# Both axes: k and v projected token-major, v spread by DMA, scores in four 32-row tiles, new orders

## The chip, the cores and the metric

The kernel runs on one core of one Trainium2 chip. The metric is the device time of one execution in microseconds (us). PE stands for TensorE, DVE for VectorE, ACT for ScalarE, POOL for GpSimd and SP for SyncE, whose queue issues all DMAs here.

## The reference

The input x is 32 images of 16x16 positions with 256 channels. Two residual blocks follow each other, each on a group norm over 32 groups:

```
x = x + window_attention(group_norm(x))     # L0: 8x8 windows, shifted by 4, 16 heads of 16,
                                            #     q and k normed, position bias, mask, softmax, bias bv and bo
x = x + axial_attention(group_norm(x))      # L1: 16 heads of 16, no softmax
# axial_attention, for the columns (axis 0) and for the rows (axis 1), sequences of 16 positions:
#   dots = (q k^T) * d**-0.5 ; out = dots v ; out @ w_out ; the two axes are added
```

Since the axial attention has no softmax, the kernel forms k^T v (16x16 for each sequence and head, called gram) and multiplies q by it.

## The kernel before

All arithmetic that counts is done in two float16 halves: each operand is split in a high part (rounded by ACT) and a low part (the rest, subtracted by POOL or DVE), and each product takes three passes (`PASSES`: high x high, low x high, high x low). Norms, softmax sums and probabilities x v stay in float32. Channels lie on the partitions, positions along the free axis; `HALF` = 512 elements is one image of 256 channels (two groups `g` of 128 x 256 positions).

Images go through a software pipeline. Each engine has a list of calls in its function `step(k)`, written out by hand, and `over_steps` runs it for k = 0, 1, 2, ...; `there(k - j)` names the image that a call works on, so in one step PE works on image k (transposes in, group norm 0, q and k of the window block), k-1 (window block), k-2 (k, v, q of the axial block and one gram), k-3 (the other gram, gram x q) and k-4 (output projection, transposes out). Nothing but the order of these calls and semaphores ties the engines together: `reach(engine, semaphore, image)` waits until the named step of that image is done, and `edge` is the same wait, written only for the first and last eight images, since in between another wait implies it. The eight banks of the accumulator memory (PSUM) are given out by a table of constants (`QK_BANK` and so on), and each bank is used by several steps in turn.

The steps that the change touches, for one image:

- `window_norms` (L466): two float32 matmuls of 512 columns against a 128x128 matrix of ones for each head. ACT then takes logarithm (`norm_logarithms`, L839) and reciprocal root, DVE scales (`scale_qk`), ACT rounds (`qk_high`), POOL forms the low part (`qk_low`), and DVE masks k (`mask_k`, L1176) into four copies `k_four`.
- `scores` (L511): 96 matmuls, each on 64 rows (two row tiles of the array), 128 weight columns and 64 moving columns; `add_bias` (DVE) and `probabilities` (ACT) follow, then `window_den`, `window_pv`.
- `window_v` (L484) and `spread_v` (DVE, L1149): v of the window block, moved from PSUM with its bias into a block-diagonal tile `v_diag`, in four instructions.
- `axial_kv`: k and v of the axial block, channels on partitions (24 matmuls of 256 columns for each axis, in helper line L433). DVE turns 32x32 blocks out of PSUM (`turn`, L1108), ACT rounds (`kv_high`, L792), POOL forms the low part (`kv_low`, helper line L949), four DMAs spread k into the block-diagonal `k_wide` (L384), DVE widens v (`widen_v`, L1116).
- `gram_matmuls` (L620): 48 matmuls for each axis, 128x128 weights, 64 moving columns. ACT (`gram_high`, L803) and DVE (`gram_low`) split the result, eight DMAs spread it (L376), `axial_out` (L643, L644) multiplies q by it in 64 matmuls.
- `group_means` (L712): two small float32 matmuls; DVE forms the variance (`group_var`, L1081 to L1087), POOL the power -1/2 (`rstd`, L954).
- `axial_y` (L660) and `result_rows` (L677): the output projection and the transposes out; `image_channels` (L693): the transposes in.

## Time and profile before

| | |
|---|---|
| median of 3 runs | 1037.58 us (1032.95 to 1038.25) |
| the profiled execution | 1042.8 us, span 1041.0 us |
| mean granted TensorE clock | 0.973 |
| PE matmul, busy | 963.9 us (93% of the span) |
| PE weight loads, busy | 831.5 us (80%) |
| DVE | 849.4 us (82%) |
| ACT | 612.0 us (59%) |
| POOL | 458.9 us (44%) |
| the DMA queue of SP | 31.7% of 16 engines |
| the chain that ended last | PE 84%, SP's queue 4%, DVE 4% |

Busy time of PE counts overlapping matmuls once. As matmuls are pipelined, what a phase of PE costs is read here from the start of its first matmul to the start of the next phase's first, not from its own duration. A row that says "idle before" tells how long the engine stood still ahead of it and who ended that.

### The profile page before, as it was taken

What the parts mean: (1) busy time and instruction counts of PE and PEld (TensorE: products, weight loads), DVE (VectorE), ACT (ScalarE), POOL (GpSimd) and SP (SyncE); (2) the same over time, 40 slices, a digit from 0 to 9 for tenths busy, and PEclk for the clock granted to TensorE, in tenths of its full rate; (3) what the DMA queues carried; (4) which work ended last, traced back from release to release, by engine and by line L of the source; (5) the groups of instructions that cost most, each with busy time, mean ns of one, the idle gap of its engine ahead of it and who ended that gap; (6) DMA issues with size and microseconds to landing.
All of it is one profiled execution on the core that took longest, in us unless ns stands there. A gap on an engine that the chain in (4) does not pass through costs nothing.

```text
span 1041.0 us, 42676 instructions
## 1 busy us (share of the span) xinstructions
PE 963.9 (93%) x18068; PEld 831.5 (80%) x18068; DVE 849.4 (82%) x1684; ACT 612.0 (59%) x881; POOL 458.9 (44%) x329
## 2 busy tenths in 40 slices
PE   2468999999999999999999999999999999999874
PEld 2347888888888988888888988888888888888763
DVE  3658898888888988888889988888888988888831
ACT  2335566666665666656666666656666666666531
POOL 5123554444445444545455544545455444454420
PEclk9879999999999999999999999999999999999976
DMA  5102323333333333333333333333333333333322
GB/s 165 40 1 43 48 44 55 44 56 56 61 62 58 54 48 52 56 58 59 64 60 59 58 48 46 58 59 57 64 60 57 54 48 50 58 49 50 53 46 48
DMA packets 432673, 57.38 MB, mean 55 GB/s; under 512 B 413268, under 2 KB 431974, under 8 KB 432486
## 3 DMA queue, kind: packets, MB, share of 16 engines
q1 hardware_dynamic: 432486, 54.65, 31.7%
q8 instruction: 146, 2.39, 1.0%
q14 instruction: 41, 0.34, 0.1%
HBM read 12.63 MB, written 8.40 MB: 20 GB/s over the span
## 4 chain that ended last, share of the span: by engine, by line
PE 84%; SPq 4%; DVE 4%; issue 3%; ACT 2%; DMA 2%; POOL 1%; POOLq 0%; DVEq 0%; ACTq 0%
PE ps L433 35%; PE ps L620 8%; PE ps L660 7%; PE ps L643 6%; PE ps L511 5%; PE ps L466 4%; PE ps L484 3%; PE ps L644 3%; PE ps L544 3%; PE ps L526 3%; PE ps L712 2%; SPq L376 2%; PE ps L677 2%; PE ps L693 1%; DMA gram_wide<-gram 1%
## 5 line engine op out<-in xcount | busy, mean ns | idle before, releaser
L949 POOL TENSOR_TENSOR kv<-kv,kv 128x1024 f16<-128x1024 f32 x64 | 152.4, 2381 | 153.4 <-ACT kv L792 153.4
L792 ACT ACTIVATE kv<-kv 128x1024 f16<-128x1024 f32 x64 | 88.0, 1375 | 115.5 <-DVE kv L1108 115.5
L433 PE MATMUL ps<-xn,w_k 128*128 128x256 f16 x1152 | 147.3, 279 | 4.3 <-issue 4.0
L433 PE MATMUL ps<-xn,w_q 128*128 128x256 f16 x1152 | 142.9, 274 | 7.2 <-issue 7.2
L949 POOL TENSOR_TENSOR xn<-xn,xn 128x512 f16<-128x512 f32 x64 | 74.7, 1167 | 163.5 <-ACT xn L822 163.5
L620 PEld LDWEIGHTS ps<-v_wide,k_wide 128*128 128x128 f16 x3072 | 101.7, 98 | 32.7 <-issue 23.1
L433 PEld LDWEIGHTS ps<-xn,w_q 128*128 128x128 f16 x1152 | 110.9, 98 | 20.7 <-issue 7.7
L433 PEld LDWEIGHTS ps<-xn,w_k 128*128 128x128 f16 x1152 | 110.2, 100 | 20.9 <-issue 4.8
L954 POOL TENSOR_TENSOR stat<-stat,small 128x2 f32<-128x2 f32 x64 | 44.1, 689 | 184.3 <-DVE stat L1087 184.3
L643 PE MATMUL ps<-q,gram_wide 128*128 128x32 f16 x2048 | 111.3, 177 | 11.1 <-DMA gram_wide<-gram 11.1
L643 PEld LDWEIGHTS ps<-q,gram_wide 128*128 128x128 f16 x2048 | 108.5, 97 | 13.9 <-DMA gram_wide<-gram 13.2
L620 PE MATMUL ps<-v_wide,k_wide 128*128 128x64 f16 x3072 | 107.4, 195 | 10.6 <-DMA k_wide<-kv 5.8
L644 PE MATMUL ps<-q,gram_wide 128*128 128x16 f16 x2048 | 110.6, 169 | 0.0
L1191 DVE RECIPROCAL den_inv<-ps 128x512 f32<-128x512 f32 x32 | 107.3, 3352 | 2.9 <-PE ps L526 2.9
L644 PEld LDWEIGHTS ps<-q,gram_wide 128*128 128x128 f16 x2048 | 106.1, 97 | 0.6
L1129 DVE SCALAR_TENSOR_TENSOR gram<-ps,gram 128x1024 f16<-128x1024 f32 x64 | 85.0, 1328 | 23.7 <-ACT gram L803 22.7
L1108 DVE STREAM_TRANSPOSE kv<-ps 128x1024 f32<-128x1024 f32 x64 | 80.0, 1250 | 19.4 <-PE ps L433 19.4
L433 PE MATMUL ps<-xn,w_v 128*128 128x256 f16 x768 | 95.8, 275 | 0.0
L660 PE MATMUL ps<-o,w_o 128*128 128x256 f16 x768 | 92.0, 278 | 3.5 <-POOL o L949 3.5
L803 ACT ACTIVATE gram<-ps 128x1024 f16<-128x1024 f32 x64 | 83.6, 1306 | 13.1 <-PE ps L620 12.5
L660 PEld LDWEIGHTS ps<-o,w_o 128*128 128x128 f16 x768 | 76.6, 100 | 13.6 <-issue 3.6
L433 PEld LDWEIGHTS ps<-xn,w_v 128*128 128x128 f16 x768 | 76.0, 99 | 9.8
(110 smaller groups left out, 1918.2 us busy)
## 6 DMA issues: line engine op xcount, KB each, us to landing
k_wide<-kv SPq DMA_DIRECT2D x256, 64.0 KB, 2.3
gram_wide<-gram SPq DMA_DIRECT2D x512, 32.0 KB, 2.4
x_in<-x SPq DMA_DIRECT2D x32, 128.0 KB, 2.6
x_in<-x SPq DMA_DIRECT2D x64, 64.0 KB, 2.6
out<-y_out SPq DMA_DIRECT2D x32, 128.0 KB, 2.0
out<-y_out SPq DMA_DIRECT2D x64, 64.0 KB, 2.3
probs<-L_conv_w_qkv SPq DMA_DIRECT2D x1, 768.0 KB, 6.7
x<-L_conv_w_qkv SPq DMA_DIRECT2D x1, 768.0 KB, 8.4
```

The costliest lines, as they stand in the source:

```text
L433: last = pe.matmul(dst, w[:, wp, c, m * P:m * P + P], act[:, xp, c * TOK:(c + 1) * TOK], start=(n == 0), stop=(n == 5))
L511: last = pe.matmul(ps[:, S_BANK[g] + t, at:at + N], k_four[rows, kp, g, w, 2 * q:2 * q + 2].rearrange("p h n -> p (h n)"), qk[rows, 0, qp, ...
L620: last = pe.matmul(dst, k_wide[a][:, s, :, :, kp].rearrange("p q e -> p (q e)"), v_wide[a][:, s, :, :, vp].rearrange("p q e -> p (q e)"), ...
L643: pe.matmul(dst.rearrange("p (t i) -> p t i", t=2), high, q1[a][:, :, cols], start=True, stop=False)
L644: last = pe.matmul(dst[:, 0:SEQ], low, q1[a][:, 0, cols], start=False, stop=True)
L660: last = pe.matmul(ps[:, Y_BANK, g * TOK:(g + 1) * TOK], w_l1[a]["o"][:, wp, c2, g * P:(g + 1) * P], o1[a][:, xp, c2 * TOK:(c2 + 1) * TOK] ...
L792: act.activation(halves(kv[a][:], 0), kv32[a][:].rearrange("p t n -> p (t n)"), ACT.Copy).then_inc(kv_hi[a], 1)
L803: act.activation(gram_half(a, 0), ps[:, G_BANK[a]:G_BANK[a] + 2, :].rearrange("p b n -> p (b n)"), ACT.Copy, scale=GS / (WS * WS)).then_in ...
L949: return pool.tensor_tensor(dst, whole, high, ALU.subtract)
L1108: dve.transpose(dst, src).then_inc(kv_turned[a], 1)
L1129: dve.scalar_tensor_tensor(gram_half(a, 1), ps[:, G_BANK[a]:G_BANK[a] + 2, :].rearrange("p b n -> p (b n)"), GS / (WS * WS), gram_half(a, ...
L1191: dve.reciprocal(den_inv[:], ps[:, DEN_BANK, :]).then_inc(den_inverted, 1)
```

## The change

- The axial k and v are projected with positions on the partitions (`axial_kv`: 12 matmuls of 512 columns for each axis, xn stationary, weights moving). For axis 0 the positions have to come in column order, so a second rounded copy of the normed image, `xn_turned`, is made (`turned_high` on ACT, `turned_low` on POOL), and `axial_q(0)` reads it too. DVE's `turn` and `widen_v` go; ACT reads PSUM twice for each axis, once rounded (`token_high`) and once whole (`token_copy`); POOL forms the low part (`token_low`).
- Now v, not k, is spread, by eight DMAs for each axis (`spread_v_rows`, both halves in one, runs of 256 elements) in place of four. The gram is 48 matmuls of 32 weight columns and 256 moving columns, in four column tiles.
- `scores` is 96 matmuls on 32 rows (four row tiles, each into a bank of its own), and `mask_k` writes two copies in place of four. `window_norms` and `group_means` are cut into four 32x32 tiles on the diagonal of the array.
- `spread_v` of the window block moves from DVE to ACT, four activations; bv goes through Wo into `bo_col` once at the start.
- Every bank is given out anew, and every engine's `step` has a new order; an image now takes seven steps (k to k-6) in place of five.

```diff
-k_four = sb("k_four", [P, 2, G, NW, 4, N], F16)
...
-kv = [sb(f"kv_{a}", [P, 2, G * BLOCKS, 32, 2], F16) for a in range(2)]
-k_wide = [sb(f"k_wide{a}", [P, G * BLOCKS, 4, 32, 2], F16) for a in range(2)]
-v_wide_both = sb("v_wide", [P, 2, G * BLOCKS, 2, 32, 2], F16)
-v_wide = [v_wide_both[:, a] for a in range(2)]
-gram = [sb(f"gram{a}", [P, G * SEQ, 2, DH, 2], F16) for a in range(2)]
+kv = [sb(f"kv_{a}", [P, 2, 2, 2 * D], F16) for a in range(2)]
+v_wide = [sb(f"v_wide{a}", [P, 8, 2, 2, D], F16) for a in range(2)]
+xn_turned = sb("xn_turned", [P, 2, HALF], F16)
+gram_both = sb("gram", [P, 2, G * SEQ, 2, DH, 2], F16)
...
-QK_BANK, NORM_BANK, V_BANK, DEN_BANK, PV_BANK, Z_BANK = 0, 4, 5, 1, 3, 7
-S_BANK, KV_BANK, Q_BANK = (6, 0), (3, 3), (5, 2)
-G_BANK, O_BANK, GM_BANK = (4, 6), (0, 6), (2, 3)
-Y_BANK, YT_BANK, XT_BANK = 2, 5, 3
+LATE = 4
+QK_BANK, NORM_BANK, V_BANK, DEN_BANK, PV_BANK, Z_BANK = 3, 5, 3, 3, 4, 7
+S_BANK, KV_BANK, Q_BANK = (0, 5), (5, 5), (2, 7)
+G_BANK, O_BANK, GM_BANK = (3, 0), (0, 6), (1, 5)
...
-    def spread_k(a, img):
+    def spread_v_rows(a, img):
         reach(sp, kv_lo[a], img)
-        for q in range(4):
-            rows = slice(32 * q, 32 * q + 32)
-            sp.dma_start(k_wide[a][rows, :, q].rearrange("p x c t -> p x (c t)"),
-                         kv[a][rows, 0].rearrange("p x c t -> p x (c t)")).then_inc(k_spread[a], 16)
+        for s in range(8):
+            rows = slice(SEQ * s, SEQ * s + SEQ)
+            sp.dma_start(v_wide[a][rows, s].rearrange("p l t n -> p (l t) n"),
+                         kv[a][rows, :, :, D:2 * D].rearrange("p l t n -> p (l t) n")).then_inc(v_spread[a], 16)
...
-            last = pe.matmul(ps[:, NORM_BANK + t, :], head16[:], qk_sq[:, t, :], start=True, stop=True)
+            for q in range(4):
+                rows = slice(32 * q, 32 * q + 32)
+                last = pe.matmul(ps[rows, NORM_BANK + t, :], head16[rows, rows], qk_sq[rows, t, :],
+                                 start=True, stop=True)
...
             for w in range(NW):
                 cols = slice(w * N, (w + 1) * N)
+                at = g * TOK + w * N
                 for n, (kp, qp) in enumerate(PASSES):
-                    for t in range(2):
-                        rows = slice(64 * t, 64 * t + 64)
-                        at = q * TOK + w * N
-                        last = pe.matmul(ps[:, S_BANK[g] + t, at:at + N],
-                                         k_four[rows, kp, g, w, 2 * q:2 * q + 2].rearrange("p h n -> p (h n)"),
+                    for q in range(4):
+                        rows = slice(32 * q, 32 * q + 32)
+                        last = pe.matmul(ps[:, S_BANK[q // 2] + q % 2, at:at + N],
+                                         k_two[rows, kp, g, w].rearrange("p h n -> p (h n)"),
                                          qk[rows, 0, qp, g, cols], start=(n == 0), stop=(n == 2))
-        last.then_inc(scores_done[g], 1)
+        last.then_inc(scores_done, 1)
...
-            for g in range(G):
-                last = project(ps[:, KV_BANK[a] + t, g * TOK:(g + 1) * TOK], w_l1[a][m], xn[1], g)
+            reach(pe, kv_copied[0], img)
+            edge(pe, biased[1], earlier(img, -1))
+        for t in range(2):
+            n = 0
+            for c in range(2):
+                for wp, xp in PASSES:
+                    last = pe.matmul(ps[:, KV_BANK[a] + t, :], src[:, xp, c * TOK + t * P:c * TOK + t * P + P],
+                                     w_l1[a]["kv"][:, wp, c, :], start=(n == 0), stop=(n == 5))
...
-        for s in range(G * BLOCKS):
-            dst = ps[:, G_BANK[a] + s // 8, (s % 8) * 64:(s % 8) * 64 + 64]
-            for n, (kp, vp) in enumerate(PASSES):
-                last = pe.matmul(dst, k_wide[a][:, s, :, :, kp].rearrange("p q e -> p (q e)"),
-                                 v_wide[a][:, s, :, :, vp].rearrange("p q e -> p (q e)"),
-                                 start=(n == 0), stop=(n == 2))
...
+        for g in range(G):
+            for t in range(2):
+                for n, (kp, vp) in enumerate(PASSES):
+                    for q in range(4):
+                        own = slice(g * P + 32 * q, g * P + 32 * q + 32)
+                        dst = ps[32 * q:32 * q + 32, G_BANK[a] + g, t * TOK:(t + 1) * TOK]
+                        last = pe.matmul(dst.rearrange("p (s e) -> p s e", e=32), kv[a][:, kp, t, own],
...
-            last = pe.matmul(ps[:, GM_BANK[layer], 0:6].rearrange("p (g v) -> p g v", v=3), group8[:],
-                             halves[:, :, h, :], start=(h == 0), stop=(h == 1))
+            for q in range(4):
+                rows = slice(32 * q, 32 * q + 32)
+                last = pe.matmul(ps[rows, GM_BANK[layer], 0:6].rearrange("p (g v) -> p g v", v=3),
+                                 group8[rows, rows], halves[rows, :, h, :], start=(h == 0), stop=(h == 1))
...
-    def kv_high(a, img):
-        reach(act, kv_turned[a], img)
-        reach(act, k_spread[a], previous(img), 64)
-        reach(act, v_widened[a], previous(img))
-        act.activation(halves(kv[a][:], 0), kv32[a][:].rearrange("p t n -> p (t n)"), ACT.Copy).then_inc(kv_hi[a], 1)
+    def token_high(a, img):
+        reach(act, kv1_proj[a], img)
+        reach(act, v_spread[a], previous(img), 128)
+        reach(act, gram_done[a], previous(img))
+        act.activation(kv[a][:, 0], ps[:, KV_BANK[a]:KV_BANK[a] + 2, :], ACT.Copy).then_inc(kv_hi[a], 1)
+    def token_copy(a, img):
+        reach(act, kv1_proj[a], img)
+        reach(act, kv_lo[a], previous(img))
+        act.activation(kv32[a][:], ps[:, KV_BANK[a]:KV_BANK[a] + 2, :], ACT.Copy).then_inc(kv_copied[a], 1)
+    def turned_high(img):
+        reach(act, gn_small[1], img, GN_STEPS)
+        reach(act, kv1_proj[0], previous(img))
+        reach(act, q1_proj[0], previous(img))
+        act.activation(in_seq(xn_turned[:, 0, :]), along(xn32[1][:], 0), ACT.Copy).then_inc(turned_hi, 1)
...
+    def spread_v(img):
+        reach(act, v_proj, img)
+        reach(act, pv_done, previous(img))
+        if is_first(img):
+            act.wait_ge(zeroed, 1)
+        for half in range(2):
+            rows = slice(64 * half, 64 * half + 64)
+            src = ps[rows, V_BANK, :].rearrange("p (a b d) -> p a b d", b=2, d=DH)
+            for b in range(2):
+                dst = v_diag[64 * b:64 * b + 64, half].rearrange("p t a d -> p (t a) d")
+                last = act.activation(dst[:, :, DH * b:DH * b + DH], src[:, :, b, :], ACT.Copy, scale=1.0 / WS)
+        last.then_inc(v_ready, 1)
...
-    def kv_low(a, img):
+    def token_low(a, img):
         reach(pool, kv_hi[a], img)
+        reach(pool, kv_copied[a], img)
         reach(pool, gram_done[a], previous(img))
-        low(halves(kv[a][:], 1), kv32[a][:].rearrange("p t n -> p (t n)"), halves(kv[a][:], 0)).then_inc(kv_lo[a], 1)
+        reach(pool, v_spread[a], previous(img), 128)
+        low(kv[a][:, 1], kv32[a][:], kv[a][:, 0]).then_inc(kv_lo[a], 1)
+    def turned_low(img):
+        reach(pool, turned_hi, img)
+        low(in_seq(xn_turned[:, 1, :]), along(xn32[1][:], 0), in_seq(xn_turned[:, 0, :])).then_inc(turned_lo, 1)
...
-    def turn(a, img):
...
-    def widen_v(a, img):
...
-    def spread_v(img):
...
-        for h in range(4):
-            last = dve.tensor_scalar(dst[:, :, :, h, :], src, four_mask[:, h:h + 1], None, ALU.mult)
+        dst = k_two[:].rearrange("p t g w h n -> p t (g w) h n")
+        for h in range(2):
```

Two of the new orders, in a step of the middle. TensorE, from probabilities x v of before (`window_pv`) to the output projection (`axial_y`). The names: `x32` and so on count equal matmuls, `xn0` and `xn1` are the normed images of the two blocks, `w1_q` is a weight of axis 1. Before:

```order
L544 MATMUL ps<-probs,v_diag 32x64 x32
L620 MATMUL ps<-v_wide,k_wide0 128x64 x48
L433 MATMUL ps<-xn0,w_q 128x256 x12
L433 MATMUL ps<-xn0,w_k 128x256 x12
L433 MATMUL ps<-o,w_o 128x256 x12
L693 MATMUL ps<-ident,x_in 128x128 x4
L466 MATMUL ps<-qk_sq,head16 128x512 x2
L620 MATMUL ps<-v_wide,k_wide1 128x64 x48
L712 MATMUL ps<-stat1,group8 128x6 x2
L484 MATMUL ps<-w_v,xn0 128x256 x12
L660 MATMUL ps<-o1_0,w0_o 128x256 x6
```

TensorE in the changed kernel, from the scores to the output projection of the window block:

```order
L523 MATMUL ps<-qk,k_two 128x64 x96
L652 MATMUL ps<-v_wide0,kv_0 32x256 x48
L443 MATMUL ps<-xn1,w1_q 128x256 x12
L747 MATMUL ps<-stat0,group8 32x6 x8
L611 MATMUL ps<-w0_kv,xn_turned 128x512 x12
L538 MATMUL ps<-probs,small 32x256 x8
L554 MATMUL ps<-probs,v_diag 32x64 x32
L652 MATMUL ps<-v_wide1,kv_1 32x256 x48
L611 MATMUL ps<-w1_kv,xn1 128x512 x12
L443 MATMUL ps<-xn0,w_q 128x256 x12
L443 MATMUL ps<-xn0,w_k 128x256 x12
L443 MATMUL ps<-o,w_o 128x256 x12
```

The three matmul groups in column tiles (sums, probabilities x v, one gram) now stand together, k/v projection closes the step, and the square norms come after `window_qk`, `window_out` and `result_rows`.

GpSimd, one step of before, from the second block's `rstd` on (`stat1`; `kv_0` and `kv_1` are the two axes, `qk` is `qk_low`):

```order
L954 TENSOR_TENSOR stat1<-stat1,small 128x2
L949 TENSOR_TENSOR xn1<-xn32_1,xn1 128x512
L949 TENSOR_TENSOR qk<-qk32,qk 128x2x512
L949 TENSOR_TENSOR kv_0<-kv32_0,kv_0 128x1024
L954 TENSOR_TENSOR stat0<-stat0,small 128x2
L949 TENSOR_TENSOR xn0<-xn32_0,xn0 128x512
L949 TENSOR_TENSOR kv_1<-kv32_1,kv_1 128x1024
L949 TENSOR_TENSOR o<-o32,o 128x512
L949 TENSOR_TENSOR o1_0<-o1_32_0,o1_0 128x512
L949 TENSOR_TENSOR o1_1<-o1_32_1,o1_1 128x512
```

and one step of the changed kernel, from `token_low` of axis 0 on:

```order
L1019 TENSOR_TENSOR kv_0<-kv32_0,kv_0 128x1024
L1024 TENSOR_TENSOR stat1<-stat1,small 128x2
L1019 TENSOR_TENSOR kv_1<-kv32_1,kv_1 128x1024
L1019 TENSOR_TENSOR qk<-qk32,qk 128x2x512
L1019 TENSOR_TENSOR xn_turned<-xn32_1,xn_turned 128x512
L1024 TENSOR_TENSOR stat0<-stat0,small 128x2
L1019 TENSOR_TENSOR xn1<-xn32_1,xn1 128x512
L1019 TENSOR_TENSOR o1_0<-o1_32_0,o1_0 128x512
L1019 TENSOR_TENSOR xn0<-xn32_0,xn0 128x512
L1019 TENSOR_TENSOR o1_1<-o1_32_1,o1_1 128x512
L1019 TENSOR_TENSOR o<-o32,o 128x512
```

`qk_low` stood behind `rstd` and one half-size subtraction; now it stands behind `rstd` of the second block and the whole `token_low` of axis 1.

## Rows read from the trace of the kernel before

**Rows 1.** By stretch: us; PE, PEld, DVE, ACT, POOL busy; granted clock; DMA.
```profile
0.00:186.74 186.74, 139.62 (x2312) 114.87 (x2313) 132.69 (x284) 90.45 (x136) 72.19 (x53) 0.93 0.28 57
186.74:923.67 736.93, 731.92 (x14102) 637.77 (x14101) 648.88 (x1275) 470.58 (x675) 349.61 (x250) 1.00 0.34 56
505.65:534.75 29.10, 29.10 (x569) 25.48 (x565) 25.95 (x52) 18.77 (x27) 14.01 (x12) 1.00 0.34 56
923.67:1041.00 117.33, 92.41 (x1658) 78.91 (x1656) 67.81 (x125) 50.93 (x70) 37.10 (x27) 0.87 0.30 47
```

**Rows 2.** PE's timeline in one step: start us, us, what.
```profile
505.65 1.10 PE L544 MATMUL ps<-probs,v_diag 128*32 128x64 f32 x64
506.68 1.63 PE L620 MATMUL ps<-v_wide,k_wide 128*128 128x64 f16 x48
...
512.08 0.60 PE L693 MATMUL ps<-ident,x_in 128*128 128x128 f32 x4
512.51 1.88 PE L466 MATMUL ps<-qk_sq,head 128*128 128x512 f32 x4
514.23 1.61 PE L620 MATMUL ps<-v_wide,k_wide 128*128 128x64 f16 x48
515.68 0.59 PE L712 MATMUL ps<-stat,group 128*128 128x6 f32 x4
516.13 1.47 PE L484 MATMUL ps<-w_v,xn 128*128 128x256 f16 x12
517.43 2.78 PE L660 MATMUL ps<-o,w_o 128*128 128x256 f16 x24
520.05 0.18 PE L643 MATMUL ps<-q,gram_wide 128*128 128x32 f16 x1
...
521.66 1.47 PE L433 MATMUL ps<-xn,w_k 128*128 128x256 f16 x12
...
526.03 1.57 PE L511 MATMUL ps<-qk,k_four 64*128 64x64 f16 x96
527.54 1.48 PE L433 MATMUL ps<-xn,w_k 128*128 128x256 f16 x12
```

**Rows 3.** DVE's groups that go or shrink: count, then busy us, mean ns.
```profile
L1108 DVE STREAM_TRANSPOSE kv<-ps 128x1024 f32<-128x1024 f32 x64 | 80.0, 1250 | 19.4 <-PE ps L433 19.4
L1116 DVE TENSOR_SCALAR v_wide<-kv,small 128x1024 f16<-128x1024 f16 x128 | 57.1, 488 | 6.0 <-POOL kv L949 3.1
L1149 DVE SCALAR_TENSOR_TENSOR v_diag<-ps,bv_rows 64x256 f32<-64x256 f32 x128 | 53.8, 420 | 1.3
L1176 DVE TENSOR_SCALAR k_four<-qk,small 128x1024 f16<-128x1024 f16 x128 | 53.4, 486 | 4.3 <-POOL qk L949 4.3
```

**Rows 4.** ACT's groups that price what it gains.
```profile
L803 ACT ACTIVATE gram<-ps 128x1024 f16<-128x1024 f32 x64 | 83.6, 1306 | 13.1 <-PE ps L620 12.5
L839 ACT ACTIVATE qk_sq<-ps,small 128x1024 f32<-128x1024 f32 x32 | 36.1, 1130 | 2.5 <-PE ps L466 2.5
L834 ACT ACTIVATE qk_sq<-ps 128x1024 f32<-128x1024 f32 x32 | 32.7, 1023 | 27.6 <-PE ps L433 27.6
L880 ACT ACTIVATE x_t<-ps 128x256 f32<-128x256 f32 x32 | 12.3, 384 | 28.6 <-DVE x L1205 26.6 <-PE ps L693 2.0
```

**Rows 5.** POOL's timeline in the same step.
```profile
517.14 0.69 POOL L954 TENSOR_TENSOR stat<-stat,small 128x2 f32<-128x2 f32 x1 [4.96 <-DVE stat L1087]
...
521.29 2.14 POOL L949 TENSOR_TENSOR qk<-qk 128x1024 f16<-128x1024 f32 x1
...
527.89 2.37 POOL L949 TENSOR_TENSOR kv<-kv,kv 128x1024 f16<-128x1024 f32 x1 [4.46 <-ACT kv L792]
```

**Rows 6.** DVE's timeline: first and last instruction of one `group_var`.
```profile
516.31 0.16 DVE L1081 COPY stat<-ps 128x4 f32<-128x4 f32 x1
...
516.89 0.17 DVE L1087 TENSOR_SCALAR stat<-stat 128x2 f32<-128x2 f32 x1
```

**Rows 7.** SP's queue, one DMA issue of a spread: ns min/median/max.
```profile
L376 SPq DMA_DIRECT2D gram_wide<-gram x512: 585/632/2058, 96.3 to 1022.4; - x171
```

More of the change, by code:

```diff
@@ L269, in build, with place @@
         table = sb("table", [HEADS, 3, REL * REL])
+        def place(pair):
+            return 2 * (pair % 4) + pair // 4
         def windows(ap):
@@ L402, in step @@
                     load_image(img)
-            over_steps(step, 8)
+                for img in there(k - 5):
+                    spread_gram(0, img)
+                    spread_gram(1, img)
+            over_steps(step, 10)
             for b in range(2):
@@ L526, in window_den @@
                     last = pe.matmul(ps[32 * q:32 * q + 32, DEN_BANK, g * TOK:(g + 1) * TOK], ones_pair,
-                                     probs[:, pair, :], start=True, stop=True)
+                                     probs[:, place(pair), :], start=True, stop=True)
                 last.then_inc(den_done, 1)
@@ new lines, in gram_matmuls @@
+                    edge(pe, biased[0], earlier(img, -2))
+                for g in range(G):
+                    for t in range(2):
[4 more added lines that the diff above has]
+                                last = pe.matmul(dst.rearrange("p (s e) -> p s e", e=32), kv[a][:, kp, t, own],
+                                                 v_wide[a][:, :, vp, t, own], start=(n == 0), stop=(n == 2))
@@ L819, in normed_high @@
                 reach(act, gn_small[layer], img, GN_STEPS)
-                for read in ((qk_proj, v_proj), (*kv1_proj, *q1_proj))[layer]:
+                for read in ((qk_proj, v_proj), (kv1_proj[1], q1_proj[1]))[layer]:
                     reach(act, read, previous(img))
@@ L911, in step @@
                     probabilities(1, img)
[L912 to L933 removed]
+            over_steps(step, 7)
         @block.gpsimd
@@ L979, in step @@
             def step(k):
+                for img in there(k - 5):
+                    o1_low(1, img)
+                for img in there(k - 2):
+                    o_low(img)
+                for img in there(k - 3):
+                    token_low(0, img)
                 for img in there(k - 2):
                     rstd(1, img)
-                    normed_low(1, img)
+                for img in there(k - 3):
+                    token_low(1, img)
                 for img in there(k - 1):
```

521 lines of the change are left out of this document (254 added, 267 removed).

## Prediction

> **What bounds the kernel now.** I read the table of stretches first [rows 1]. The kernel has three parts. From 0 to 186.74 us the pipeline fills, and matmuls run in 139.62 us of it. Then 25 steps, from the input transposes of image 6 to those of image 31, take 736.93 us with a matmul running in 731.92, at the granted clock 1.00, which is the higher of the two levels (2.4 GHz). The last 117.33 us hold 92.41 of matmuls at a mean clock of 0.87. A step of the middle takes 736.93/25 = 29.48 us, and in a quiet one (505.65 to 534.75) 29.10 with PE busy in all 29.10. Per step DVE is busy 648.88/25 = 26.0 us, ACT 18.8, POOL 14.0. So TensorE bounds the middle, DVE stands close behind it, and 0.38 us a step is lost to late inputs.
>
> Busy time of PE says little on prices, so next I read PE's timeline from one phase's start to the next's [rows 2]: probabilities x v 506.68 - 505.65 = 1.03; input transposes 0.43; norms 1.72; one gram 1.45; group means 0.45; v of the window block 1.30; output projection 2.62; gram x q 1.61; scores 1.51. A projection of 12 matmuls costs 1.31 (two of them make the 2.62), 109 ns for 256 columns.
>
> **The change on TensorE.** What a column costs I take from the projection: at 2.4 GHz 256 columns are 106.7 ns, the other 2.4 ns are per matmul.
> - k and v, both axes: 48 matmuls of 256 columns become 24 of 512. The columns stay, 24 x 2.4 ns = 0.06 us goes.
> - Probabilities x v is the row for tiles: 32 float32 matmuls of 64 columns, two records each. The norms show what a float32 column costs: 1.72 us for 1024 columns, 1.68 ns. 2048 such columns one after another would be 3.44 us; in four column tiles they took 1.03, against 0.86 for four at a time. So four tiles do run at once here, with 0.17 us over it.
> - Gram: 48 matmuls of 256 columns in four column tiles are 12 x 106.7 ns = 1.28 us plus that 0.17 = 1.45, as before. Ends: 1.28 (the second one follows a phase of the same tiling) and 1.53 (the excess taken in proportion, 1.03/0.86). I take 0 for both.
> - Scores: 96 matmuls of 64 columns are 96 x 26.7 = 2.56 us in a row, 1.28 in two row tiles; they take 1.51, 15.7 ns each. In four row tiles the columns need 0.64. But each matmul still loads 128 weight columns of its own, and gram x q shows that loads can bound: 64 matmuls of 32 and 16 columns take 1.61 us, 25 ns each, where their columns need 10. If loads of four tiles overlap, scores take about 0.64 + 0.23 = 0.87 (0.75 at the pace of two); if the loads set the 15.7 ns, they stay at 1.51. I take 1.2, nearer to the row of the scores themselves: 0.3 us goes.
> - Norms: the same 1024 float32 columns in four tiles at once, 1.72 plus 0.17, so 0.15 us is added. Ends: 0, and one tile after another (the last rival). Group means: 0.45 now, mostly waiting for loads; smaller loads, more matmuls: 0, between -0.2 and +0.3 each.
>
> Sum for a quiet step: 29.10 - 0.06 - 0.3 + 0.15 = 28.9.
>
> One figure of the Trainium skill bears on this. The trace shows 3.44/1.03 = 3.3 for four column tiles [rows 2]. The skill (TensorE: Matmul & The Clock Gate, section Measured speedup vs the span model) gives 3.07 for four row tiles and 512 columns, somewhat less. By it the norms would be 2.2 us and the scores 0.83, as an estimate from that page, and the step would come to about 28.9 too.
>
> **The other engines.** DVE loses, per image, two turns of 80.0/64 = 1.25, four v_wide at 57.1/128 = 0.45, four v_diag at 0.42 and two of four k copies at 0.42 [rows 3]: 6.8 us, and comes to 19.2. ACT rounds k and v as before, but from PSUM (1.3 for 1.3 to 1.4, nothing), and gains two copies of 1024 elements at 1.02, `turned_high` at half of 1.31, and `spread_v` in four instructions at 0.38 to 0.42 [rows 4]: 4.3 us, so 23.1. POOL gains `turned_low`, half of 2.37 [rows 5]: 15.2. SP issues 38 DMAs a step for 30, at 0.63 us each [rows 7]: 23.9 us for 18.9, under a period of 29 but no longer light. None of them is the bound by load; `turned_high`, the copies and `spread_v` lie beside PE's work as long as the chains below have room.
>
> **The chains.** With the new orders I laid PE's prices end to end and asked of each wait how early its signal comes. Most have 0.4 to 1.5 us to spare. The closest starts at the end of the norms and ends at the scores, and it holds a step that looks unrelated: group means of the second block share banks 5 and 6 with the norms, so they wait for ACT's logarithm; POOL's `rstd` waits for them, and `token_low` of axis 1 and `qk_low` are queued behind `rstd` (the order of POOL above). Logarithm 1.13 [rows 4], means 0.45 [rows 2], variance 516.89 + 0.17 - 516.31 = 0.75 [rows 6], `rstd` 0.69, `token_low` 2.37, `qk_low` 2.14 [rows 5], two mask copies 0.84 [rows 3]: 8.37, and eight handovers between engines at about 0.1 make 9.2. (The variance's end to `rstd`'s start is 0.08: rows 6 and 5.) PE has in that place gram x q twice, means, transposes, output projection, v and q of axis 0: 1.61 x 2 + 0.45 + 0.43 + 2.62 + 1.30 + 1.31 = 9.3. So 0.1 us is spare, and small delays elsewhere will use it up now and then; as DVE, which carried most of the lateness before, is 6.8 us lighter, I take 0.2 us of stalls for the 0.38 of before. Period 28.9 + 0.2 = 29.1, for 29.48: 25 x 0.38 = 9.5 us gone.
>
> **Start and end.** The pipeline is seven steps deep for five. Depth alone costs nothing where PE has work; it costs where the chain of 9.2 us stands in steps that lack the gram x q and output projection to cover it. In steps 2 and 3 these 5.9 us are missing, in step 4 the 2.6 of the output projection: some 14 us idle. Before, the same stretch was not full either: 186.74 - 139.62 = 47 us without a matmul, about 37 of them by image 0 itself, which remain, and 10 that this replaces. At the end 117.33 - 92.41 = 25 us are waits for the spreads of the last image; the turn goes, eight issues for four come in (5.0 us for 2.5). At the start I take +4; the other steps outside the middle win like those in it, some 7 x 0.4 = 3 us, and the longer issues and the missing turn at the end about cancel, with 3 us to the good since the last steps of both axes no longer wait for two DMA rounds of k: together -2, between -12 and +15.
>
> Sum: 1042.8 - 9.5 - 2 = 1031 against the profiled execution. The median of the runs is 5.2 us below that execution, so 1031 - 5 = 1026; as the scores' and gram's ends lie more below than above what I took, I put 1024.
>
> **Rivals.**
> - *The tiles give all they can.* Scores 0.75, gram 1.28 once: 28.9 - 0.45 - 0.17 = 28.3, 32 x 0.6 = 19 us less: 1005. For it: four column tiles run at once in rows 2. Against: the loads of 128 columns.
> - *The chain binds.* If handovers cost 0.2 instead of 0.1, or POOL's two long subtractions run 0.3 longer, the chain is 10.0 against 9.3, PE stands 0.7 at the scores in every step, the period is 29.6: no gain in the middle, 1035 to 1042. For it: only 0.1 us spare by my sum, and ACT, which answers three times in it, goes from 18.8 to 23.1 us. Against: all handovers that I see are short.
> - *Tiles bring nothing.* Scores 1.51, gram 1.53 twice, norms 1.72 x 1.03/0.86 = 2.06: 29.10 - 0.06 + 0.16 + 0.34 = 29.5 and 0.2 of stalls, again 1035 to 1045.
> - *Slower: the four norm tiles run one after another.* They lie on four different row groups but write one bank, where the scores were given a bank for each row tile. Each then costs the full 1.72: 6.9 for 1.72, 5.2 us a step, also in the chain: 32 x 5.2 = 165, near 1190. Half of it (two at a time) is 1.7 a step, 1080. It decides from about 0.4 us a step on. No row of before has two row tiles in one bank at once. Against: the four column tiles of rows 2 also share a bank, on different partitions, as these do. The Trainium skill (TensorEngine Tiling (Array Packing), section Gotcha 1: PSUM Pressure) says different row tiles cannot access the same bank simultaneously; no row here shows it for tiles on different partitions.
>
> **How the numbers follow.** Forecast 0.45; all the tiles can give 0.17; the chain binds 0.16; tiles bring nothing 0.10; norm tiles serialised, wholly or half, 0.12. About 0.5% (5 us) is what a measurement can tell from no change. Forecast and the first rival are faster (0.62, less 0.01 for the forecast's upper tail: 0.61); the second and third split between same (0.16, with that tail 0.17) and slower (0.10); the last is slower, 0.22 in all. Range: from 995, with the best tiles and a good end, to 1055, which takes in the chain and a start 15 us worse, and leaves out most of the last rival; the forecast's own is 1008 to 1036.
>
> **What the profile will show.** Right: clock 1.00 and PE busy nearly whole in the middle, a period near 29.1; scores from start to next start 0.8 to 1.5, norms 1.7 to 2.1, gram 1.3 to 1.53; DVE busy near 19 us a step, ACT 23, POOL 15. The chain shows as idle time before the scores, ended by DVE's k_two. Serialised norms show as 5 us or more from the norms' start to gram x q. The forecast is wrong if the period is under 28.4 or over 29.6, or if the start (up to the transposes of image 6) is over 200 us.

## The result and the profile after

| | before | changed |
|---|---|---|
| median of 20 runs each, side by side | 1038.27 us (1032.95 to 1040.29) | 1033.3 us (1029.24 to 1037.66) |
| the profiled execution | 1042.8 us, span 1041.0 | 1035.9 us, span 1034.1 |
| PE busy | 963.9 us | 941.8 us |
| DVE, ACT, POOL busy | 849.4, 612.0, 458.9 us | 677.3, 720.3, 491.8 us |

The changed kernel takes 0.9956 of the time before, with a 95% interval of 0.9943 to 0.9969: faster, by 5 us (0.44%). The forecast was 13.6 us, 1024 for 1037.58. The direction and the range held, the size did not.

The answer to [rows 1], the changed kernel by stretch (us; busy time of PE, PEld, DVE, ACT, POOL; granted clock; DMA share; GB/s). The borders are the same events, the input transposes of image 6 and of image 31:

```profile
0.00:184.18 184.18, 133.41 (x2276) 90.11 (x2277) 109.19 (x228) 103.47 (x166) 74.93 (x54) 0.86 0.27 52
184.18:910.60 726.42, 711.29 (x14409) 530.43 (x14401) 514.10 (x975) 554.33 (x851) 372.44 (x275) 1.00 0.37 56
910.60:1034.10 123.50, 97.06 (x1797) 72.79 (x1788) 53.97 (x96) 62.51 (x91) 44.40 (x32) 0.92 0.35 53
```

The middle went from 736.93 to 726.42, the start from 186.74 to 184.18, the end from 117.33 to 123.50: -10.5, -2.6 and +6.2, together -6.9 us of span. A step of the middle now takes 726.42/25 = 29.06 us. Per step DVE is busy 20.6, ACT 22.2, POOL 14.9. New is what PE does inside the middle: before, a matmul ran in 731.92 of 736.93 us, so PE was idle for 5.0; now it is idle for 15.1 of 726.42.

PE's timeline in one step of the changed kernel, the answer to [rows 2] (start us, us, what, and in brackets the idle time ahead and who ended it):

```profile
556.20 1.92 PE L478 MATMUL ps<-qk_sq,head 32*32 32x512 f32 x16
...
559.75 0.30 PE L747 MATMUL ps<-stat,group 32*32 32x6 f32 x16
559.99 0.66 PE L725 MATMUL ps<-ident,x_in 128*128 128x128 f32 x4
...
566.01 1.47 PE L443 MATMUL ps<-xn_turned,w_q 128*128 128x256 f16 x12
567.42 0.95 PE L523 MATMUL ps<-qk,k_two 32*128 32x64 f16 x96
568.30 0.95 PE L652 MATMUL ps<-v_wide,kv 128*32 128x256 f16 x28
569.79 0.73 PE L652 MATMUL ps<-v_wide,kv 128*32 128x256 f16 x20 [0.55 <-issue]
570.45 1.48 PE L443 MATMUL ps<-xn,w_q 128*128 128x256 f16 x12
571.87 0.30 PE L747 MATMUL ps<-stat,group 32*32 32x6 f32 x16
572.10 2.76 PE L611 MATMUL ps<-w_kv,xn_turned 128*128 128x512 f16 x12
574.80 1.07 PE L538 MATMUL ps<-probs,small 128*32 128x256 f32 x16
575.69 1.08 PE L554 MATMUL ps<-probs,v_diag 128*32 128x64 f32 x64
576.58 1.49 PE L652 MATMUL ps<-v_wide,kv 128*32 128x256 f16 x48
578.00 0.82 PE L611 MATMUL ps<-w_kv,xn 128*128 128x512 f16 x3
```

Read from start to next start: scores (L523) 568.30 - 567.42 = 0.88, group means (L747) 0.24 and 0.23, sums of the softmax (L538) 0.89, probabilities x v (L554) 0.89, the second gram (L652) 1.42. The first gram took 2.15 here, and its matmuls stand still for 0.55 us in the middle of the phase, ended by "issue", that is by nothing the profile shows.

I laid all 25 steps side by side, each phase from its start to the next. The shortest value of each phase, summed, is taken as what the step costs with no stall; the mean over that is stall. (A wait that comes in every step is hidden in the shortest value, so this is a reading and not a proof.)

```
                      shortest        mean over shortest
                    before  changed    before  changed
scores               1.50     0.88      0.03     0.15
group means, two     0.88     0.48      0.00     0.10
sums of softmax      1.00     0.89      0.00     0.00
probabilities x v    1.03     0.89      0.13     0.02
grams, two           2.89     2.85      0.18     0.58
norms                1.72     1.85      0.01     0.00
the rest            20.03    20.25      0.08     0.12
a step              29.05    28.09      0.43     0.97
```

So the step without stalls is 0.96 us shorter, and 0.54 of that was given back in new stalls, 0.40 of them in the two grams. In the waits of PE over the whole run (us in total, times, longest us) the changed kernel has:

```profile
PE ps L652 <- issue: 12.8, 19, 1.4
PE ps L652 <- DMA v_wide<-kv: 7.7, 4, 3.0
```

where L652 is the gram, and before:

```profile
PE ps L620 <- DMA k_wide<-kv: 5.8, 3, 3.1
PE ps L620 <- issue: 3.9, 8, 1.1
```

### The profile page after: what moved, and what is told of

The parts are those of the page before. It is cut to its first block, busy times and chain, and to the rows that moved or that the text cites. A ratio compares the mean times of both kernels' runs of the same rounds, so it can differ in the third digit from the quotient of the medians.

```text
span 1034.1 us, 43471 instructions
## 1 busy us (share of the span) xinstructions
PE 941.8 (91%) x18464; PEld 693.3 (67%) x18464; DVE 677.3 (65%) x1299; ACT 720.3 (70%) x1106; POOL 491.8 (48%) x361
## 4 chain that ended last, share of the span: by engine, by line
PE 84%; SPq 5%; issue 4%; DVE 4%; ACT 2%; DMA 1%; POOL 1%; POOLq 0%; DVEq 0%; ACTq 0%
PE ps L443 20%; PE ps L611 15%; PE ps L652 8%; PE ps L695 8%; PE ps L678 6%; PE ps L478 5%; PE ps L496 4%; PE ps L679 3%; PE ps L538 3%; PE ps L523 3%; PE ps L554 2%; SPq L386 2%; SPq L394 2%; PE ps L725 2%; PE ps L747 1%
## 5 line engine op out<-in xcount | busy, mean ns | idle before, releaser
L652 PE MATMUL ps<-v_wide,kv 128*32 128x256 f16 x3072 | 100.9, 275 | 22.0 <-issue 12.8
L1243 DVE RECIPROCAL den_inv<-ps 128x512 f32<-128x512 f32 x32 | 107.4, 3355 | 13.5 <-PE ps L538 13.5
L443 PE MATMUL ps<-xn,w_q 128*128 128x256 f16 x768 | 97.4, 277 | 8.5 <-issue 5.6
L1019 POOL TENSOR_TENSOR xn_turned<-xn,xn_turned 128x512 f16<-128x512 f32 x32 | 45.7, 1428 | 115.5 <-ACT xn_turned L838 115.5
L1197 DVE SCALAR_TENSOR_TENSOR gram<-ps,gram 128x1024 f16<-128x1024 f32 x64 | 83.9, 1311 | 25.2 <-ACT gram L849 24.9
L652 PEld LDWEIGHTS ps<-v_wide,kv 128*32 128x32 f16 x3072 | 79.3, 97 | 31.0 <-issue 19.8
L1257 DVE TENSOR_TENSOR x<-z,x_t 128x256 f32<-128x256 f32 x64 | 24.3, 421 | 113.9 <-ACT z L937 113.9
L443 PEld LDWEIGHTS ps<-xn,w_q 128*128 128x128 f16 x768 | 73.1, 99 | 31.7 <-issue 16.5
L611 PE MATMUL ps<-w_kv,xn_turned 128*128 128x512 f16 x384 | 89.7, 384 | 2.3 <-DVE probs L1235 0.8
L1235 DVE TENSOR_TENSOR probs<-ps,bias_mask 128x1024 f32<-128x1024 f32 x64 | 75.4, 1219 | 23.7 <-PE ps L523 23.7
L1019 POOL TENSOR_TENSOR o<-o,o 128x512 f16<-128x512 f32 x64 | 75.6, 1183 | 31.1 <-ACT o L862 31.1
L611 PE MATMUL ps<-w_kv,xn 128*128 128x512 f16 x384 | 88.5, 380 | 1.0 <-ACT kv L832 0.8
L695 PEld LDWEIGHTS ps<-o,w_o 128*128 128x128 f16 x768 | 77.1, 101 | 14.1 <-issue 3.3
```

The costliest lines, as they stand in the source:

```text
L443: last = pe.matmul(dst, w[:, wp, c, m * P:m * P + P], act[:, xp, c * TOK:(c + 1) * TOK], start=(n == 0), stop=(n == 5))
L611: last = pe.matmul(ps[:, KV_BANK[a] + t, :], src[:, xp, c * TOK + t * P:c * TOK + t * P + P], w_l1[a]["kv"][:, wp, c, :], start=(n == 0), ...
L652: last = pe.matmul(dst.rearrange("p (s e) -> p s e", e=32), kv[a][:, kp, t, own], v_wide[a][:, :, vp, t, own], start=(n == 0), stop=(n == 2))
L695: last = pe.matmul(ps[:, Y_BANK, g * TOK:(g + 1) * TOK], w_l1[a]["o"][:, wp, c2, g * P:(g + 1) * P], o1[a][:, xp, c2 * TOK:(c2 + 1) * TOK] ...
L1019: return pool.tensor_tensor(dst, whole, high, ALU.subtract)
L1197: dve.scalar_tensor_tensor(gram_half(a, 1), ps[:, G_BANK[a]:G_BANK[a] + 2, :].rearrange("p b n -> p (b n)"), GS / (WS * WS), gram_half(a, ...
```

## Experiments

The question was what these stalls wait for. Theory 1: an input is late, exponentials, `gram_low` or v. Theory 2, called the fetch theory below: PE's own instructions are late. The trace has a queue that carries instructions:

```profile
q8 instruction: 149, 2.44, 1.0%
```

It is read on all through the run: 149 packets of 16 KB (16384 bytes). The trace has 38174 instructions of PE, weight loads and semaphore waits counted; 149 x 16384 / 38174 gives 64 bytes for one, so a packet holds 256. Before, it was 146 packets for 37477 instructions. A step of the changed kernel holds 1187, so 4.6 packets, and the borders between packets fall on other phases in each next step. I listed every idle time of PE above 0.3 us in the middle, with the last instruction packet that started before its end (us):

```
changed kernel                          before
packet    PE goes on  after   idle      packet    PE goes on  after   idle
229.11    231.70      2.59    0.97      208.09    210.79      2.69    0.55
401.85    404.27      2.43    0.75      238.92    241.78      2.86    0.50
460.25    462.68      2.42    0.93      329.33    331.76      2.43    0.66
567.14    569.79      2.65    0.55      387.55    390.65      3.11    0.60
713.23    715.56      2.33    1.39      798.60    801.23      2.63    0.32
13 such, 11.3 us, all 2.33 to 2.95      6 such, 3.1 us, 2.43 to 3.11
```

The columns are the packet's start, PE's next matmul, the distance, and how long PE had been idle; five of each kernel are shown. Before has a seventh idle time, of 0.35 us, which the spread of the gram ended (`gram_wide`, 3.25 us after a packet); it is not counted. A stall ends nearly the same time after a packet starts, in whatever image it falls. That is what theory 2 says: PE went through its instructions faster than the next packet came. The place fits too: scores and a gram are 192 + 96 instructions in 0.88 + 1.42 = 2.3 us, more than a packet in less time than the 2.4 us or so from a packet's start to the first use of it.

The numbers of the instructions say it most directly. Count PE's instructions from 0 at the start of the trace, weight loads and semaphore waits included, and divide each number by 256. The matmul at which one of these stalls ends leaves the remainder 193 or 194, in all 13 of the changed kernel and all 6 of before: every stall stands at the same place in a block of 256, whatever phase falls there. And the excess over the shortest phases sits where such a border falls: 116 of the 525 phases in the middle hold one, and they have 20.5 of the 24.2 us of excess (before: 114 of 575, 8.6 of 10.7 us). Of the 50 grams the 19 with a border have all 14.6 us of the grams' excess, the 31 without have 0.0.

Three experiments test this: two moved the work around these places, one changed the number of instructions alone.

**1. The projection between scores and gram** (`swap_q1`):

```diff
 for img in there(k - 3):
-    gram_matmuls(0, img)
     axial_q(1, img)
+    gram_matmuls(0, img)
```

> The changed kernel with one exchange in TensorE's order: the q projection of axis 1 (24 instructions in 1.41 us) stands between the scores (192 instructions, weight loads included, in 0.88 us) and the first gram (96 in 1.43), not behind both. Fetch theory: TensorE's own instructions come in pieces of 16 KB (256 instructions), and where it passes the rest of what it holds in less than about 2.5 us it stands still; the two dense phases are now apart, so the first gram's mean falls from 1.65 us to under 1.5 and the group means' wait with it, 0.2 to 0.3 us a step. Late-input theory (stalls are late signals of POOL, ACT or the v spread): the gram's excess stays. By both, the softmax sums may now wait up to 0.3 us, as the gram's result comes 1.4 us later. Time against the changed kernel: fetch -8 to 0 us, late inputs 0 to +10.

Measured: 0.9985 [0.997, 1.0], 1036.84 us; a step 29.18. The first gram's stall fell from 0.22 to 0.02 a step, as late instructions say, but the projection k/v of axis 0 rose from 2.69 to 3.07, and the second gram from 1.79 to 1.86. By its time alone, some 3 us above the changed kernel by the two ratios, the run lies where late inputs were expected; only the phases tell the two theories apart. In the waits of PE of this kernel:

```profile
PE ps L538 <- ACT probs L873: 10.6, 29, 1.8
PE ps L652 <- issue: 9.2, 9, 1.3
```

PE's sums of softmax now stand for ACT's exponentials, since the gram that ACT and DVE serve came later. The 16 of these above 0.3 us in the middle end anything from 2.4 to 6.2 us after a packet starts, at instructions with any remainder from 24 to 247: that is how a late input looks beside a late packet. The gain in one place was paid in another.

**2. The second gram at the end of the step** (`gram1_last`), with ACT's calls reordered to match:

```diff
-for img in there(k - 3):
-    gram_matmuls(1, img)
 for img in there(k - 2):
     axial_kv(1, img)
+for img in there(k - 3):
+    gram_matmuls(1, img)
```

> The changed kernel with the second gram moved behind the k/v projection of axis 1 on TensorE, so that it no longer follows probabilities x v (128 instructions in 0.89 us) directly; ACT's order is fitted (q rounded first, then the copy of axis 1, o, the gram, the rounding of axis 1). Fetch theory: the second gram's mean falls from 1.79 us to 1.45 to 1.5, 0.3 us a step, 10 us in all, if the later gram spread (2.6 us) does not make the first gram or gram x q wait. Late-input theory: the excess stays or moves to the gram x q of axis 1; time equal or up to 15 us more.

Measured: 1.0332 [1.03, 1.0363]; a step 30.13. That is outside what either theory allowed for the time. The second gram took 1.43 in every step, no stall at all. But from probabilities x v to the projection behind it it now takes 1.30 at the shortest (+0.4), and 0.9 us were added ahead of the output projection of the window block, which now follows the gram more closely. The waits of PE:

```profile
PE ps L443 <- DVE q L1193: 12.0, 16, 0.9
PE ps L611 <- ACT kv L832: 10.2, 30, 2.1
```

Both additions are there in the shortest step too, so they are waits for ACT and DVE that come every time and not late packets. The excess over the shortest phases fell from 0.97 to 0.69 us a step, while the shortest phases grew from 28.09 to 29.44. Taking the stall away by this order costs more in waits than it gives.

**3. The grams in twice as many matmuls** (`gram_halves`): the same columns and products, 96 matmuls of 128 columns for each axis in place of 48 of 256.

```diff
-for n, (kp, vp) in enumerate(PASSES):
-    for q in range(4):
+for part in (slice(0, 4), slice(4, 8)):
+    for n, (kp, vp) in enumerate(PASSES):
+        for q in range(4):
...
-    last = pe.matmul(dst.rearrange("p (s e) -> p s e", e=32), kv[a][:, kp, t, own],
-                     v_wide[a][:, :, vp, t, own], start=(n == 0), stop=(n == 2))
+            last = pe.matmul(dst[:, part], kv[a][:, kp, t, own], v_wide[a][:, part, vp, t, own],
+                             start=(n == 0), stop=(n == 2))
```

> The changed kernel with each gram matmul of 256 moving columns cut in two of 128: the same columns, 96 matmuls for 48 in each gram, 192 more instructions a step. If columns bound a gram, its shortest time stays near 1.43 us (192 instructions in it, as dense as the scores). Fetch theory: the mean of both grams rises far above the shortest, by 0.5 to 1.2 us each for 0.22 and 0.36, and the step by about 1 to 2 us (30 to 60 us in all). Late-input theory: shortest and mean stay, the time is equal within 5 us.

Measured: 1.0473 [1.0443, 1.0503], 1087.43 us, some 54 us above the changed kernel by the two ratios. The packets and PE's waits:

```profile
q8 instruction: 173, 2.83, 1.1%
...
PE ps L654 <- issue: 54.3, 44, 2.0
PE ps L654 <- DMA v_wide<-kv: 6.6, 4, 2.4
```

24 packets more are 24 x 256 = 6144 instructions, 192 for each of 32 images, as the edit adds. The step without stalls stayed at 28.12 us (a gram 1.46 for 1.43 at its shortest), so the added matmuls cost nothing by themselves; the stalls went from 0.97 to 2.82 a step, one whole microsecond in each gram. 41 idle times above 0.3 us, 47.2 us in all, end 2.24 to 3.16 us after a packet starts, at instructions with the remainders 193 to 197. PE's waits for an input of the gram did not grow (6.6 us for 7.7). This settles it for the grams: the stalls are late instructions, and their number in a short stretch is what makes them.

PE's timeline at one of them, where the packet started at 565.60:

```profile
563.95 1.12 PE L523 MATMUL ps<-qk,k_two 32*128 32x64 f16 x96
565.00 1.18 PE L654 MATMUL ps<-v_wide,kv 128*32 128x128 f16 x69
567.96 0.57 PE L654 MATMUL ps<-v_wide,kv 128*32 128x128 f16 x27 [1.78 <-issue]
```

**4. Scores two tiles at a time** (`scores_pairs`): tiles 0 and 1 finish their three passes before 2 and 3, so only two row tiles take turns.

```diff
-for n, (kp, qp) in enumerate(PASSES):
-    for q in range(4):
+for half in range(2):
+    for n, (kp, qp) in enumerate(PASSES):
+        for q in (2 * half, 2 * half + 1):
```

> The changed kernel with the 96 score matmuls ordered so that only two row tiles alternate at a time (tiles 0 and 1 through all three passes, then 2 and 3); instructions, banks and masks as they are. Four tiles run at once in the changed kernel if the scores rise from 0.88 us to about 1.5 here. Fetch theory: the scores are less dense then, so the first gram's excess (0.22 us) and some of the scores' own (0.15) go, and the step grows by only 0.2 to 0.4 us: +8 to +13 us. Late-input theory: the whole 0.6 us shows, about +20 us.

Measured: 0.9951 [0.9932, 0.997]; scores 0.93 at the shortest, for 0.88. The scores were expected at some 1.5 and the time 8 to 20 us longer, as if the fourth tile brought the gain. It doesn't: two tiles of 32 rows in turn pass at 0.93/96 = 9.7 ns a matmul where two tiles of 64 rows took 15.7 [rows 2]. What in the smaller tile makes it faster was not separated.

**5. Norms whole** (`norms_whole`), 6. **group means whole** (`means_whole`): each part of the tiling undone alone, against `head16[:]` and `group8[:]`.

```diff
-for q in range(4):
-    rows = slice(32 * q, 32 * q + 32)
-    last = pe.matmul(ps[rows, NORM_BANK + t, :], head16[rows, rows], qk_sq[rows, t, :],
-                     start=True, stop=True)
+last = pe.matmul(ps[:, NORM_BANK + t, :], head16[:], qk_sq[:, t, :], start=True, stop=True)
```

> The changed kernel with the square norms as before, two float32 matmuls of 128x128 in place of eight in four diagonal tiles. The four tiles ran at once (1.85 us); whole they take 1.72, and TensorE runs 24 instructions fewer a step of 1152. By the price 0.13 us a step goes, 4 us in all; if leaving the tiling costs the neighbours more (gram x q follows), nothing. Fetch theory: a little less, since 2% fewer instructions are fetched.

> The changed kernel with the group means as before: two 128x128 matmuls in place of eight in diagonal tiles, twice a step. By the price of before they take 0.44 us again for 0.24, so the shortest step grows by 0.4 us, 13 us in all, less what 48 fewer instructions save in stalls.

Measured: norms whole 0.9923 [0.9897, 0.9949], 1029.78 us, the lowest median of all, its interval overlapping that of the changed kernel. The row of the norms in it:

```profile
554.62 1.88 PE L476 MATMUL ps<-qk_sq,head 128*128 128x512 f32 x4
```

Start to next start they take 1.72 again, for 1.85 in tiles, and the transposes ahead are 0.09 shorter: the step without stalls is 27.83, 0.26 less. Yet the middle is 725.58 against 726.42, 0.03 a step: the stalls rose by 0.23, most in the second gram (0.52 for 0.36). With 24 instructions fewer in a step the borders fall on other phases (11 of the second grams hold one, for 10); that this explains the whole rise was not shown. Of the 0.26 us won, stalls took nearly all; in the profile 2.7 of the 3.1 us of span that it is ahead lie in the start, 1.8 of them ahead of the first image's transposes, where the kernels do not differ. Means whole: 0.995 [0.9931, 0.9969], a step without stalls 28.24, +0.15, the step itself 29.08. Expected were 0.4 a step and 13 us, from 0.44 before against 0.24. The two phases themselves did rise, to 0.36 and 0.45 from 0.24 and 0.23, but those next to them fell: the q projection ahead of one from 1.41 to 1.31, gram x q ahead of the other from 1.69 to 1.62. A phase read from start to next start leaves part of its cost with its neighbour, so the tiles of the means are worth 0.15 a step and not 0.4.

**7. The end: v of the last image by ACT's queue** (`tail`), 8. **with whole norms** (`norms_tail`).

```diff
+def spread_v_late(img):
+    reach(act, kv_lo[1], img)
+    for s in range(8):
+        rows = slice(SEQ * s, SEQ * s + SEQ)
+        act.dma_start(v_wide[1][rows, s].rearrange("p l t n -> p (l t) n"),
+                      kv[1][rows, :, :, D:2 * D].rearrange("p l t n -> p (l t) n")).then_inc(v_spread[1], 16)
...
     spread_v_rows(0, img)
-    spread_v_rows(1, img)
+    if img.n < IMAGES - 1:
+        spread_v_rows(1, img)
```

> The changed kernel with one difference: the eight DMAs that spread v of axis 1 for the last image are issued by ScalarE's queue, all others by SP's. In the changed kernel SP issues without a pause from 966 to 1003 us and the last gram waits for the sixteenth v issue. If SP's issues bound the end, the last gram starts 3 to 5 us earlier and the end with it; if the chain through TensorE, ScalarE and GpSimd bounds it, nothing changes.

> The changed kernel with whole norms and with ScalarE issuing the last image's axis 1 v spread. By the whole norms alone the time was 0.9923 of the kernel before, by the tail 3 to 5 us are added if SP bounds the end: 0.988 to 0.990.

In the changed kernel SP's queue issues for 48 us of the end with two short pauses, 1.9 us ahead of 959.85 and 0.3 ahead of 1001.35, which this view merges:

```profile
954.88 11.35 SPq L386 DMA_DIRECT2D gram_wide<-gram  x12
966.27 10.72 SPq L394 DMA_DIRECT2D v_wide<-kv  x16
977.03 2.14 SPq L400 DMA_DIRECT2D out<-y_out  x3
979.22 11.54 SPq L386 DMA_DIRECT2D gram_wide<-gram  x16
990.80 11.78 SPq L394 DMA_DIRECT2D v_wide<-kv  x16
```

and the last gram waits for the last of these:

```profile
1004.54 2.75 PE L652 MATMUL ps<-v_wide,kv 128*32 128x256 f16 x48 [2.98 <-DMA v_wide<-kv]
```

Measured: `tail` 0.995 [0.9931, 0.9969], `norms_tail` 0.9924 [0.9903, 0.9944], no different from the kernels they were made from; 0.988 to 0.990 was expected for the second. The last gram of `tail` starts 1.45 us earlier,

```profile
1003.09 1.49 PE L653 MATMUL ps<-v_wide,kv 128*32 128x256 f16 x48
```

but ACT, which now issues (993.35 to 999.35), rounds the other gram later (1001.35 for 1000.20). SP stands idle for 5.05 us and then spreads both grams of the last image, 16 issues in a row, from 1004.02 to 1015.71; in the changed kernel it does so from 1004.45 to 1016.11, hardly later. With 8 of 16 issues off SP nothing is won, so SP's queue is not the only bound there. That several chains of nearly the same length run side by side is a reading; none of them was taken away alone.

## Why the prediction was wrong in its size

**Engine loads, clock, period: near what was predicted.** DVE 20.6 us a step (19.2 said), ACT 22.2 (23.1), POOL 14.9 (15.2), clock 1.00 in the middle, period 29.06 (29.1), 10.5 us gone in the middle (9.5). But the period is right by luck, through two errors that cancel, and a reader should not take it as a proof of the sum.

Of DVE's 1.4 us above the forecast 1.0 lies in an instruction that the change did not touch, the normalising of the first block's image. Before (first) and changed:

```profile
L1097 DVE TENSOR_SCALAR xn<-x_t,stat 128x256 f32<-128x256 f32 x64 | 22.3, 392 | 0.9 <-POOL stat L954 0.9
L1185 DVE TENSOR_SCALAR xn<-x_t,stat 128x256 f32<-128x256 f32 x64 | 52.0, 855 | 2.5 <-POOL stat L1024 2.5
```

In the new order 35 of the 64 start while one of POOL's subtractions runs. Each of these ends 0.15 us after POOL's does, and half of them take 1.25 us or more; the other 29 take 0.39 to 0.43 us. In the kernel before none started beside a subtraction. With DVE busy for 20.6 of 29.06 us no wait of PE was traced to it.

**Step that failed first: the step without stalls.** Said 28.9 for 29.10, measured 28.09 for 29.05, so -0.96 and not -0.2. The sizes by term: scores -0.62, said -0.3 (I took 1.2 between 0.75 and 1.51, nearer to the old row; measured 0.88); group means -0.20 each, said 0 (with -0.2 as the lower end); sums -0.11 and probabilities x v -0.14, said nothing, though their code did not change: they follow other neighbours now. Norms +0.13, said +0.15; grams -0.04, said 0; k and v 5.27 for 5.24, said -0.06; the q projections of the axial block and the transposes together +0.2, said nothing. Undoing a part alone gives its price with the neighbours: the tiles of the norms cost 0.26 a step, those of the means gain 0.15. The first rival had the step itself at 28.3, and 28.09 is past it; that the time is not its 1005 lies in the stalls and in start and end.

**Step that failed second: the stalls.** Said 0.2 a step for 0.38, measured 0.97 for 0.43. I reckoned all stalls as late inputs and looked at DVE, which had become lighter. They were mostly late instructions, already before: of the 0.43 a step, 0.31 stood in probabilities x v and the gram, and 8.6 of the 10.7 us in phases with a packet border. Making phases shorter without making their instructions fewer is what raised them. The "issue" rows of PE's waits and the queue of instructions stood in the profile of before, at 3.9 us and 1%, and I passed over both as small. By the changed kernel's own numbers the floor would have given 25 x 0.96 = 24 us; stalls took 25 x 0.54 = 13.5 of it back. Of the changed kernel's 24.2 us of stalls 11.3 are the 13 idle times above 0.3 us, and 20.5 lie in phases that hold a packet border; 3.7, in the other 409 phases, stay unexplained.

**The chain of 9.2 against 9.3 us** did not bind. DVE's second copy of k and PE's phase before the scores:

```profile
566.13 0.87 DVE L1228 TENSOR_SCALAR k_two<-qk,small 128x1024 f16<-128x1024 f16 x2
```

The mask ends at 567.00 and scores start at 567.42, right behind the projection, with no idle time ahead. Over the whole run the scores waited for it twice, both times outside the middle:

```profile
PE ps L523 <- DVE k_two L1228: 3.6, 2, 2.2
```

From the norms' end the chain took 8.95 us in this step and PE's work 9.37: spare 0.4, for 0.1 said. Of its links, `token_low` is 2.14 us, for 2.37 of the row used [rows 5], by itself 0.23 of the difference.

**Norm tiles: not serialised.** 1.85 us, as said for tiles that run at once (1.87), against 3.4 for two at a time and 6.9 for one after another. The rival that had 0.12 is refuted on this shape: four tiles on four row groups and four column groups, one bank, different partitions. The Trainium skill (TensorEngine Tiling (Array Packing), Gotcha 1: PSUM Pressure) has different row tiles unable to access one bank at the same time; here the measurement decides, for tiles on different partitions. The Trainium skill's other figure is four row tiles at 3.07 times (TensorE: Matmul & The Clock Gate, Measured speedup vs the span model). The estimate worked out from it was 0.83 for the scores, and 0.88 was measured, nearer than my choice between the rows; for the norms it was 2.2, and 1.85 was measured.

**Start and end: the step that made the forecast too low.** Said -2, measured -2.6 + 6.2 = +3.6. Where no matmul runs, the start went from 47.1 to 50.8 us, +3.7, for +4 said. In steps 2 to 5 (each from the input transposes of its image to the next) PE is idle for 14.1 us where it was 9.6, as the chain said (14 for 10); ahead of them 3.1 us more go before the first image's transposes and 4.0 fewer in steps 0 and 1. The granted clock of the start is 0.86 for 0.93 [rows 1], a term that the forecast lacks; what it cost was not separated.

The end is where the sum failed. Its idle time went from 24.9 to 26.4, +1.5, where I had -3, from k's DMA rounds: the term for the last steps' waits has 4.5 of the 5.6 us by which start and end were missed. Matmul time in both together fell by 1.6 and not by 3; its share only moves from the start (139.62 to 133.41) to the end (92.41 to 97.06), since at the input transposes of image 31 a pipeline two steps deeper has more left to do. From these transposes to the last gram it is now 93.9 us for 87.1, with PE idle for 14.3 of them and not 10.6, and from there to the end 29.5 for 30.2. The last gram of before:

```profile
1010.79 2.74 PE L620 MATMUL ps<-v_wide,k_wide 128*128 128x64 f16 x48 [1.89 <-DMA k_wide<-kv]
```

So the whole loss stands ahead of the last gram. It still waits for the spread, now 2.98 us for 1.89, so the longer issues were not cancelled by the missing turn, as I had them. In the chain that ended last, issues of spreads by SP are 30.2% of the changed kernel's end (L394 16.5%, L386 13.7%), 37 us, and 6.7% of that of before (L376 4.3%, L384 2.4%), 8 us. That SP's queue issues nearly without a pause is shown; that it alone sets the end is refuted by `tail`; how the 6.2 us divide between queue and depth stays open.

**From the profile to the median.** The difference of 5.2 us between profiled execution and median was taken over to the changed kernel. Its own is 1035.9 - 1033.3 = 2.6, and that of before, with 20 runs instead of 3, 4.5. And the last 2 us, from 1026 down to 1024, were a guess on scores and grams. The miss adds up: start and end +5.6, middle -1.0, profile to median +2.6, guess +2 = 9.2, measured 1033.3 - 1024 = 9.3.

## What to carry to other kernels

Count instructions, not only columns: when a change shortens a phase of many small matmuls, look in how short a stretch TensorE passes 256 of them, and whether stalls marked "issue" stand there already. More, narrower matmuls cost time there even when the array has room for them (`gram_halves`: +1.9 us a step). Sum a step from the shortest value of each phase, start to next start, and keep what lies over it as a term of its own, with its cause looked up before it is carried over. An order that only moves a stall to another place gives nothing back (`swap_q1`, `gram1_last`). At the end of a pipeline add up the issues of each DMA queue: a load that is light over a whole step can still lead the chain there.

## What the runs showed of the hardware

- TensorE's instructions arrive during the run, in packets of 16 KB, 256 instructions each. The idle times of TensorE above 0.3 us in the middle that no semaphore explains ended 2.2 to 3.2 us after the start of such a packet in 60 of 60 cases (before 6, changed 13, `gram_halves` 41), and each at the same place in a block of 256 instructions (remainders 193 to 197, 58 of them 193 or 194). Pairing packets and blocks in their order, none of the 1166 such borders in the middle of the ten kernels was passed sooner than 2.17 us after its packet's start. With 192 instructions more a step the kernel lost 1.85 us a step and its shortest phases nothing.
- A weight load and a matmul of 64 columns on a 32-row tile pass at 9.2 ns for the pair (0.88/96), 9.7 with only two tiles in turn; on 64-row tiles it was 15.7. With 32 and 16 columns on the whole array it was 25 (gram x q, 1.61/64).
- Four diagonal 32x32 float32 tiles of 512 columns in one bank run at once: 1.85 us for what two whole matmuls do in 1.72. Here the tiles gain nothing.
- A float32 TENSOR_SCALAR of DVE (128x256) that started while a subtraction of POOL ran ended 0.147 to 0.154 us after POOL's end in 35 of 35 cases and took up to 1.29 us; the 29 others took 0.39 to 0.43.
